# Token sums on one engine, an earlier row of means, and values turned by DMA, in an attention and ternary FFN kernel

## The chip, the cores and the metric

One Trainium2 chip, all 8 of its cores. Each core runs the same program on its own 2048 of the 16384 tokens and exchanges nothing with the others. The metric is the device time in microseconds of the slowest core.

## What is computed

The reference, cut to what matters (H = 16 heads of 128, hidden size 2048):

```
xn = (x - mean(x)) / sqrt(var(x) + 1e-5)
q, k, v = [(xn @ w.T).reshape(b, s, 16, 128) for w in (wq, wk, wv)]
q, k = rope(q), rope(k)                 # angle from the position, per token
scores = einsum('bshd,bstd->bsht', q, k) / sqrt(128)      # heads of one token
attn = einsum('bsht,bstd->bshd', softmax(scores), v)
w_scale = max(mean(abs(weight)), 1e-6)
w_quant = clip(round(weight / w_scale), -1, 1)
a_scale = max(abs(xn), per token)
x_quant = clip(round(xn * 127 / a_scale), -127, 127)
ffn = (x_quant @ w_quant.T) * w_scale * a_scale / 127
out = x + attn.reshape(b, s, 2048) @ wo.T + ffn
```

The attention goes over the 16 heads of each token, not over tokens. The rotation is the same for all heads of a token, so it falls out of q times k and the kernel leaves it out.

## The kernel before

A core takes its 2048 tokens in two halves of 1024 (h = 0, 1), a half in two column groups of 512 (t = 0, 1), and works in transposed form, features on the 128 partitions. TensorE goes through ten stages: projections SQ, SK, SV of half 0, then of half 1, then output projection SO and FFN stage SF of half 0, then SO and SF of half 1. SQ, SK, SV and SO are 32 groups each of 16 accumulated 128x128x512 matmuls (line 569). The attention of half 0 is laid between the groups of stage (1, SQ), that of half 1 between those of (0, SO), one batch of 32 tokens a group.

**A step s of an attention** on TensorE: scores of batch s+2 (line 644); `turn` of batch s: four 128x128 transposes of the weights (line 660) and four of the values (line 663) into one PSUM bank; `mix` of batch s-1 (line 675); then one group of the stage. VectorE takes the row maxima (826), copies the turned bank to `ATV[b % 2]` (842), takes reciprocals (835); ScalarE does the exponentials (1065) and writes the mixed batch (1089); GpSimd normalises the weights (1154).

**Output projection.** For each tile s the residual x is loaded (`xr_load`, line 440), centred with the row of negative means in `BA` by GpSimd (`centre_residual`, 1170) into a buffer `tb`, multiplied with the row `BB`, rounded and clipped by VectorE (854, 857, 859: the quantised tokens `XQ`), and the projection is added to the tile by VectorE (926). In half 0 there is one such buffer `tb`, in half 1 two; centring waits until the buffer's tile is quantised.

**The FFN stage** is a 2x2 block product by Winograd's scheme with seven products of 8 matmuls each (line 618) for each of 8 blocks b, 56 in all, in an order written out by hand (`SEQ`). Products m = 2 and 5 take quantised tokens as they are; 4, 3, 1, 6, 7 take sums of them: x4 = x21 - x11, x3 = x12 - x22, x1 = x11 + x22, x6 = x12' + x1, x7 = x21' + x1 (a prime: already replaced by x3 or x4). VectorE makes x4 (line 872), x1 (877) and x6 (881) in four instructions of 1024 columns each; GpSimd makes x3 (1198) and x7 (1205) in eight of 512. The first blocks are interleaved: m = 2, 5, 4, 3 for b = 0, 1, 2, then (0,1) (1,1) (0,6) (1,6) (0,7) (1,7) (2,1) (2,6) (2,7); then b = 3 to 7 one after another. ScalarE copies m = 2 into an f buffer (`keep_m2`, 1084), three of them, the third in `BA`; VectorE adds to it and scales outputs by the row of y scales in `S` (894, 898, 912, 917, 919), two buffers; GpSimd adds each output to its y tile (1217), and SP stores it.

**Order on the queues.** SP issues loads and stores in one program order. After the FFN factors are stored it loads `BB`, then `S` (both with waits for those stores, as the rows take their buffers), then per tile `xr_load`, from s = 24 on with factor loads between; then `BB` of half 1, and in the stage a factor load per two products (four units of two products ahead), the stores of y, and the residual tiles of half 1. The row of means of half 1 is loaded into `BA` at product (6,6), when b = 5 has left the f buffer there. GpSimd's queue loads the projection weights; VectorE's and GpSimd's work is called at the groups of TensorE (`GROUPS`).

```
if h == 0 and (b, m) == (6, 6):
    e.wait_ge(v_y[2], 6)
    e.wait_ge(v_y[3], 6)
    load_row(BA, NEGMEAN, 1, d_BA)
```

## Time and profile before

| | us |
|---|---|
| median of 3 runs (1206.49 to 1207.9) | 1206.7 |
| the profiled execution | 1206.83 |
| its span, slowest core (core 0; cores 1195.3 to 1205.3) | 1205.3 |
| TensorE busy in matmuls | 1159.3 (96%) |
| VectorE busy | 637.4 (53%) |
| ScalarE busy | 295.7 (25%) |
| GpSimd busy | 474.2 (39%) |

The span goes from the first to the last instruction of the slowest core, and the time of the execution is 1.5 us longer. A wait in the profile is idle time of an engine, put down to the instruction that ended it. In rows of the trace PE is TensorE, DVE VectorE, ACT ScalarE, POOL GpSimd, SPq the issue of DMAs by SyncE; L569 is line 569 of the kernel, and "sc<-R,W" is what an instruction writes and reads. Mean granted clock of the cores' TensorE: 0.989 to 0.997 of full.

### The profile page before, as it was taken

The numbers are of one execution on the slowest core, as the hardware profiler recorded it, in microseconds if no ns is written. First come the engines' busy times: TensorE is split into PE (matmuls) and PEld (weight loads), VectorE is DVE, ScalarE is ACT, GpSimd is POOL, SyncE is SP. The second block draws the span as 40 slices with busy tenths as digits, with TensorE's granted clock in tenths as the row PEclk, the third lists the DMA queues.
The fourth block names the chain that finished last, engine by engine and source line by source line (L and its number), as shares of the span: only waits on it lengthen the run. The fifth ranks groups of instructions, "written<-read, shape, count | busy, mean of one in ns | idle before, by whom it ended". The sixth has DMA issues, their size and how long they took to land.

```text
span 1205.3 us, 19136 instructions; the slowest of 8 cores (1195.3 to 1205.3 us)
## 1 busy us (share of the span) xinstructions
PE 1159.3 (96%) x6172; PEld 557.4 (46%) x6172; DVE 637.4 (53%) x945; ACT 295.7 (25%) x826; POOL 474.2 (39%) x430
## 2 busy tenths in 40 slices
PE   3999999999999999999999999999989989999898
PEld 2444444444445555544444445555534434444343
DVE  5568423434445565423323216788774529878544
ACT  5656300000006666400000005555300000000000
POOL 0010012323223545434443424555584434446744
PEclk9999999999999999999999999999999998999999
DMA  9599779999997676798988986665358899543674
GB/s 250 125 228 241 108 143 213 217 206 207 208 185 147 124 151 139 134 193 183 179 174 173 182 156 123 125 121 127 114 158 241 260 215 210 114 128 118 217 238 166
DMA packets 78209, 209.08 MB, mean 173 GB/s; under 512 B 8352, under 2 KB 8480, under 8 KB 76064
## 3 DMA queue, kind: packets, MB, share of 16 engines
q1 hardware_dynamic: 59680, 140.73, 39.8%
q0 software_dynamic: 18432, 67.12, 37.6%
q8 instruction: 53, 0.87, 0.3%
q14 instruction: 44, 0.36, 0.1%
HBM read 243.43 MB, written 31.49 MB: 228 GB/s over the span
## 4 chain that ended last, share of the span: by engine, by line
PE 87%; DMA 6%; POOL 3%; DVE 2%; issue 2%; SPq 0%; POOLq 0%; DVEq 0%
PE mm L569 71%; PE mm L618 4%; PE sc L618 4%; DMA KV<-x 2%; PE tr L618 2%; DMA BA<-rows 2%; POOL R L1205 1%; PE av L618 1%; PE tr L660 1%; PE av L675 1%; PE tr L663 1%; PE sc L644 1%; POOL KV L1217 1%; DMA W<-wq 1%; DMA out<-KV 1%
## 5 line engine op out<-in xcount | busy, mean ns | idle before, releaser
L569 PE MATMUL mm<-R,W 128*128 128x512 bf16 x4096 | 899.2, 380 | 8.0 <-DVE G L926 7.1
L569 PEld LDWEIGHTS mm<-R,W 128*128 128x128 bf16 x4096 | 398.0, 98 | 476.8 <-issue 12.7
L818 DVE CAST KV<-mm 128x512 bf16<-128x512 f32 x64 | 44.2, 691 | 206.1 <-PE mm L569 206.1
L1045 ACT ACTIVATE KV<-mm 128x512 bf16<-128x512 f32 x64 | 38.2, 597 | 384.3 <-PE mm L569 384.3
L1154 POOL TENSOR_TENSOR G<-G,rsum 128x512 bf16<-128x512 bf16 x64 | 66.2, 1035 | 133.8 <-DVE rsum L835 133.8
L1065 ACT ACTIVATE G<-sc,nmax 128x128 bf16<-128x128 f32 x256 | 90.5, 365 | 109.8 <-DVE nmax L826 107.8
L1217 POOL TENSOR_TENSOR KV<-KV,G 128x512 f32<-128x512 f32 x60 | 80.2, 1337 | 82.7 <-DVE G L912 54.0
L1170 POOL TENSOR_TENSOR G<-KV,BA 128x512 f32<-128x512 f32 x60 | 75.7, 1267 | 37.7 <-DMA KV<-xr 18.8
L854 DVE TENSOR_TENSOR G<-G,BB 128x512 f32<-128x512 f32 x64 | 62.5, 977 | 31.4 <-POOL G L1170 31.0
L618 PE MATMUL sc<-R,W 128*128 128x512 bf16 x288 | 66.7, 379 | 10.4 <-POOL R L1205 7.3
L1140 POOL DMA_DIRECT2D W<-wk x32 | 19.1, 596 | 139.2 <-PE mm L569 135.3
L618 PE MATMUL mm<-R,W 128*128 128x512 bf16 x320 | 73.8, 384 | 0.0
L1140 POOL DMA_DIRECT2D W<-wv x32 | 21.7, 677 | 129.6 <-PE mm L569 126.1
L1140 POOL DMA_DIRECT2D W<-wq x32 | 18.0, 563 | 124.8 <-PE mm L569 89.2
L1084 ACT ACTIVATE G<-sc 128x512 f32<-128x512 f32 x6 | 3.6, 597 | 236.4 <-PE sc L618 236.4
L826 DVE TENSOR_REDUCE nmax<-sc 128x4 f32<-128x512 f32 x64 | 44.0, 688 | 31.6 <-PE sc L644 31.3
L1065 ACT ACTIVATION_READ_ACCUMULATOR G<-sc,nmax 128x1 f32 x256 | 52.0, 203 | 0.0
L618 PEld LDWEIGHTS mm<-R,W 128*128 128x128 bf16 x320 | 31.8, 99 | 39.5 <-issue 3.1
L764 DVE TENSOR_TENSOR R<-G,BB 128x512 bf16<-128x512 f32 x32 | 24.8, 777 | 47.4 <-POOL G L1147 47.4
L618 PEld LDWEIGHTS sc<-R,W 128*128 128x128 bf16 x288 | 28.1, 98 | 46.0 <-issue 13.4
L771 DVE TENSOR_REDUCE S<-G 128x1 f32<-128x1024 f32 x32 | 38.8, 1214 | 17.2 <-DMA G<-wf 17.2
L842 DVE COPY G<-tr 128x1024 bf16<-128x1024 bf16 x64 | 43.6, 681 | 4.6 <-PE tr L663 4.5
(102 smaller groups left out, 1079.1 us busy)
## 6 DMA issues: line engine op xcount, KB each, us to landing
W<-wfq SPq DMA_DIRECT2D x56, 512.0 KB, 5.4
G<-wf SPq DMA_DIRECT2D x48, 512.0 KB, 7.8
KV<-x SPq DMA_DIRECT2D x16, 1024.0 KB, 11.5
W<-wq POOLq DMA_DIRECT2D x32, 512.0 KB, 8.6
W<-wk POOLq DMA_DIRECT2D x32, 512.0 KB, 8.3
W<-wv POOLq DMA_DIRECT2D x32, 512.0 KB, 8.3
W<-wo POOLq DMA_DIRECT2D x32, 512.0 KB, 7.4
KV<-xr SPq DMA_DIRECT2D x60, 256.0 KB, 4.2
```

The costliest lines, as they stand in the source:

```text
L569: m = e.matmul(mm[n % 4][:], W[u % NW][:, c * 128:(c + 1) * 128], mov, start=(c == 0), stop=(c == KC - 1))
L618: r = e.matmul(bank, W[u % NW][:, at:at + 128], mov, start=(c == 0 and m in (1, 2, 5)), stop=(c == 7), skip_group_check=True)
L771: e.tensor_reduce(wacc[:, p:p + 1], wf_buf(p), axis=AX.X, op=ALU.add, apply_absolute_value=True).then_inc(v_wa, 1)
L818: e.tensor_copy(qk_out(h, stg_, ob, t), bank_view(n, stg_)).then_inc(v_ev, 1)
L826: e.tensor_reduce(nmax[:, n % 4, :], sc[b % 2][:].rearrange("p (j c) -> p j c", c=128), axis=AX.X, op=ALU.max, negate=True).then_inc(v_mx, 1)
L842: e.tensor_copy(ATV[b % 2], tr[:]).then_inc(v_tr, 1)
L854: e.tensor_tensor(buf, buf, BB[:, t * 512:(t + 1) * 512], ALU.mult).then_inc(v_dq, 1)
L1065: m = e.activation(Abuf[b % 3][:, j * 128:(j + 1) * 128], sc[b % 2][:, j * 128:(j + 1) * 128], AF.Exp, bias=nmax[:, n % 4, j:j + 1], accum ...
L1140: e.dma_start(out=W[u % NW][:], in_=w_in[stg_][ob]).then_inc(d_w[u % NW], 16)
L1154: e.tensor_tensor(A, A, rsum[:, n % 4, :].unsqueeze(2).to_broadcast([128, 4, 128]), ALU.mult).then_inc(g_norm, 1)
L1170: e.tensor_tensor(tb[s % 2 if h else 0], y_tile(s), BA[:, (s % 2) * 512:(s % 2 + 1) * 512], ALU.add).then_inc(g_d, 1)
L1217: e.tensor_tensor(y_tile(s), y_tile(s), tb[y % 2], ALU.add).then_inc(g_y, 1)
```

## The change

Five edits. The values of half 1 are no longer transposed by TensorE: SP issues one transposing DMA a batch (`turn_values`) into a ring of four buffers, two in the place of the former `ATV[1]` and two in the upper half of `S`; four at the start, then batch s+2 ahead of tile s; `mix` waits for them. So the row `S` of half 0 is loaded only when that attention is over. The tiles of half 0 get a second buffer to quantise, in the lower half of `S`. All token sums are VectorE's, 20 instructions of 1024 columns, at products given by `SUMS_AT`. The f buffers are three for b = 0 to 2 and two from b = 3 on, so that `BA` is free after product (2,7), where the row of means is now loaded.

Cut to the changed lines and the line next to each:

```diff
@@ -63,6 +63,18 @@
     return None if h == 0 else (6, 7, 5)[b]
+def buffer(b):
+    return b if b < 3 else (b - 3) % 2
+def earlier_f(h, b):
+    if b >= 3:
+        return h * 8 + (b - 3 if b < 5 else b - 2)
+    return None if h == 0 else (7, 6, 2)[b]
@@ -153,6 +165,11 @@
 PEAK1_AT = {12 + (5 * k) // 2: 8 + k for k in range(8)}
+_sums = [(m, k) for m in (4, 3, 1, 6, 7) for k in range(4)]
+SUMS_AT = {0: _sums[0:5], 3: _sums[5:6], 4: _sums[6:7], 5: _sums[7:8], 6: _sums[8:9]}
+SUMS_AT.update({7 + i: _sums[9 + 2 * i:11 + 2 * i] for i in range(6)})
@@ -219,7 +236,11 @@
     Abuf = [Gb[:, 512 * i:512 * (i + 1)] for i in range(3)]
     ATV = [Gb[:, 1536 + 1024 * i:1536 + 1024 * (i + 1)] for i in range(2)]
+    AT = [Gb[:, 1536 + 512 * i:1536 + 512 * (i + 1)] for i in range(2)]
+    VT = [Gb[:, 2560:3072], Gb[:, 3072:3584], S[:].bitcast(BF16)[:, 1024:1536],
+          S[:].bitcast(BF16)[:, 1536:2048]]
     wf_late = [G[:, 1792:2816], BA[:]]
@@ -227,6 +248,7 @@
     tb = [G[:, 2816:3328], G[:, 0:512]]
+    tq = [[tb[0], S[:, 0:512]], tb]
@@ -253,6 +275,7 @@
     d_wf = [sem(f"d_wf{i}") for i in range(2)]
+    d_vt = [sem(f"d_vt{i}") for i in range(4)]
     d_q = [sem(f"d_q{i}") for i in range(5)]
@@ -278,8 +301,8 @@
     v_x4 = sem("v_x4")
-    g_x3 = sem("g_x3")
-    g_x7 = sem("g_x7")
+    v_x3 = sem("v_x3")
+    v_x7 = sem("v_x7")
     v_mx = sem("v_mx")
@@ -428,6 +451,23 @@
             factor_store(b, 5, quad[1], 1)
+        def turn_values(b):
+            if b == 0:
+                for g in range(4):
+                    k = INDEX[1, SV, NOB - 1, 1] - g
+                    e.wait_ge(evictor(k), EVICTED[k])
+            if b < 2:
+                e.wait_ge(p_av, NBATCH)
+            elif b == 2:
+                e.wait_ge(d_q[2], 16 * 8)
+                e.wait_ge(d_q[3], 16 * 8)
+            elif b >= 4:
+                e.wait_ge(p_av, NBATCH + b - 3)
+            e.dma_start_transpose(VT[b % 4].rearrange("p (g d) -> p g d", d=128),
+                                  KV3[:, b, 1, :]).then_inc(d_vt[b % 4], 16)
@@ -495,11 +535,12 @@
         load_row(BB, QFACTOR, 0, d_BB)
-        e.wait_ge(d_q[2], 16 * 8)
-        e.wait_ge(d_q[3], 16 * 8)
-        load_row(S, YSCALE, 0, d_S)
+        for b in range(4):
+            turn_values(b)
         for h in range(2):
             for s in range(NBATCH):
+                if h == 0 and 2 <= s and s + 2 < NBATCH:
+                    turn_values(s + 2)
                 if h == 0 or s >= 12:
@@ -507,6 +548,8 @@
                 e.wait_ge(v_xq, NBATCH)
+                e.wait_ge(p_av, 2 * NBATCH)
+                load_row(S, YSCALE, 0, d_S)
                 load_row(BB, QFACTOR, 1, d_BB)
@@ -517,10 +560,10 @@
                         xr_load(1, s)
-                if h == 0 and (b, m) == (6, 6):
-                    e.wait_ge(v_y[2], 6)
-                    e.wait_ge(v_y[3], 6)
+                if h == 0 and (b, m) == (2, 7):
+                    e.wait_ge(v_y[2], 3)
+                    e.wait_ge(v_y[3], 3)
                     load_row(BA, NEGMEAN, 1, d_BA)
@@ -607,8 +650,8 @@
                         2: (v_xq, NBATCH, 2, 1), 5: (v_xq, NBATCH, 2, 18), 4: (v_x4, 8, 1, 1),
-                        3: (g_x3, 8, 1, 1), 1: (v_x1, 8, 1, 1), 6: (v_x6, 8, 1, 1),
-                        7: (g_x7, 8, 1, 1)}[m]
+                        3: (v_x3, 8, 1, 1), 1: (v_x1, 8, 1, 1), 6: (v_x6, 8, 1, 1),
+                        7: (v_x7, 8, 1, 1)}[m]
                     e.wait_ge(key, h * of + each * c + more)
@@ -650,18 +693,19 @@
             e.wait_ge(g_norm, n + 1)
-            if b == 0:
+            if b == 0 and h == 0:
                 for g in range(2):
             for j in range(4):
-                e.transpose(tr[:, j * 128:(j + 1) * 128],
-                            Abuf[b % 3][:, j * 128:(j + 1) * 128], ident[:])
-            for j in range(4):
-                m = e.transpose(tr[:, 512 + j * 128:512 + (j + 1) * 128],
-                                KV3[:, b, 1, j * 128:(j + 1) * 128], ident[:])
+                m = e.transpose(tr[:, j * 128:(j + 1) * 128],
+                                Abuf[b % 3][:, j * 128:(j + 1) * 128], ident[:])
+            if h == 0:
+                for j in range(4):
+                    m = e.transpose(tr[:, 512 + j * 128:512 + (j + 1) * 128],
+                                    KV3[:, b, 1, j * 128:(j + 1) * 128], ident[:])
             m.then_inc(p_tr, 1)
@@ -671,10 +715,12 @@
                 e.wait_ge(v_ws, 1)
+            if h == 1:
+                e.wait_ge(d_vt[b % 4], 16 * (b // 4 + 1))
+            V, A = ((ATV[b % 2][:, 512:], ATV[b % 2]) if h == 0 else (VT[b % 4], AT[b % 2]))
             for j in range(4):
                 m = e.matmul(av[:, j * 128:(j + 1) * 128],
-                             ATV[b % 2][:, 512 + j * 128:512 + (j + 1) * 128],
-                             ATV[b % 2][:, j * 128:(j + 1) * 128],
+                             V[:, j * 128:(j + 1) * 128], A[:, j * 128:(j + 1) * 128],
                              start=True, stop=True)
@@ -839,12 +885,15 @@
                 e.wait_ge(p_av, n - 1)
-            e.tensor_copy(ATV[b % 2], tr[:]).then_inc(v_tr, 1)
+            if h == 0:
+                e.tensor_copy(ATV[b % 2], tr[:]).then_inc(v_tr, 1)
+            else:
+                e.tensor_copy(AT[b % 2], tr[:, 0:512]).then_inc(v_tr, 1)
             n = h * NBATCH + s
-            buf = tb[s % 2 if h else 0]
+            buf = tq[h][s % 2]
             ob, t = s // 2, s % 2
@@ -860,6 +909,7 @@
         def sum_tokens(h, which, k):
@@ -875,8 +925,17 @@
                 e.tensor_tensor(xs[:, X1, c, :], x11, x22, ALU.add).then_inc(v_x1, 2)
+            elif which == 3:
+                if k == 0:
+                    e.wait_ge(v_xq, (h + 1) * NBATCH)
+                e.tensor_tensor(x12, x12, x22, ALU.subtract).then_inc(v_x3, 2)
+            elif which == 7:
+                e.wait_ge(v_x4, 8 * h + 2 * k + 2)
+                e.wait_ge(v_x1, 8 * h + 2 * k + 2)
+                e.tensor_tensor(xs[:, X7, c, :], x21, xs[:, X1, c, :], ALU.add
+                                ).then_inc(v_x7, 2)
             else:
-                e.wait_ge(g_x3, 8 * h + 2 * k + 2)
+                e.wait_ge(v_x3, 8 * h + 2 * k + 2)
                 e.wait_ge(v_x1, 8 * h + 2 * k + 2)
@@ -885,7 +944,7 @@
             A, B = BANKS[b % 3]
-            fb = fbuf[b % 3]
+            fb = fbuf[buffer(b)]
             if m == 2:
@@ -988,14 +1047,9 @@
             else:
-                if ob == 0:
-                    for k in range(4):
-                        sum_tokens(h, 4, k)
                 ffn_out(h, ob)
-                if 3 <= ob < 7:
-                    sum_tokens(h, 1, ob - 3)
-                if 8 <= ob < 12:
-                    sum_tokens(h, 6, ob - 8)
+                for which, k in SUMS_AT.get(ob, ()):
+                    sum_tokens(h, which, k)
@@ -1077,11 +1131,11 @@
                 e.wait_ge(g_d, (h + 1) * NBATCH)
-            p = earlier(h, b)
+            p = earlier_f(h, b)
             if p is not None:
                 e.wait_ge(v_y[3], p + 1)
-            e.activation(fbuf[b % 3], BANKS[b % 3][0], AF.Copy).then_inc(a_c2, 1)
+            e.activation(fbuf[buffer(b)], BANKS[b % 3][0], AF.Copy).then_inc(a_c2, 1)
@@ -1161,13 +1215,16 @@
                 e.wait_ge(d_q[4], 16 * 8)
+            elif h == 0 and s == 1:
+                e.wait_ge(d_q[2], 16 * 8)
+                e.wait_ge(d_q[3], 16 * 8)
             elif h == 0:
-                e.wait_ge(v_xq, s)
+                e.wait_ge(v_xq, s - 1)
             elif h == 1 and s < 2:
                 e.wait_ge(v_xq, n - 1)
-            e.tensor_tensor(tb[s % 2 if h else 0], y_tile(s),
+            e.tensor_tensor(tq[h][s % 2], y_tile(s),
                             BA[:, (s % 2) * 512:(s % 2 + 1) * 512], ALU.add).then_inc(g_d, 1)
@@ -1191,19 +1248,6 @@
                 e.tensor_tensor(q22, q12, csum, ALU.add).then_inc(g_q, 1)
-        def sum_tokens_3(h, c):
-            e.wait_ge(v_xq, h * NBATCH + 2 * c + 18)
-            e.tensor_tensor(xblock(h, 0, 1, c), xblock(h, 0, 1, c), xblock(h, 1, 1, c),
-                            ALU.subtract).then_inc(g_x3, 1)
-        def sum_tokens_7(h, c):
-            e.wait_ge(v_x4, 8 * h + c + 1)
-            e.wait_ge(v_x1, 8 * h + c + 1)
-            e.tensor_tensor(xsum(h, X7, c), xblock(h, 1, 0, c), xsum(h, X1, c), ALU.add
-                            ).then_inc(g_x7, 1)
@@ -1236,16 +1280,8 @@
             if stg_ == SF:
-                if ob == 0:
-                    for c in range(8):
-                        sum_tokens_3(h, c)
                 if SEQ[ob][1] in Y_AT:
                     add_y(h, ob)
-                if 6 <= ob < 12:
-                    sum_tokens_7(h, ob - 6)
-                elif ob == 12:
-                    sum_tokens_7(h, 6)
-                    sum_tokens_7(h, 7)
             u = unit(h, stg_, ob)
```

## Rows read from the trace of the kernel before

**Rows 1.** The chain that ended last, in order of time: start us, us, what
```profile
50.16 310.80 PE mm L569 x1440
```

**Rows 2.** Waits of TensorE over the whole span: us in total, times, longest
```profile
PE sc L618 <- POOL R L1205: 7.3, 6, 1.7
PE mm L569 <- DVE G L926: 7.1, 1, 7.1
PE sc L618 <- DVE R L881: 3.1, 2, 1.6
...
PE av L618 <- DMA W<-wfq: 0.4, 1, 0.4
```

**Rows 3.** Timeline, a step of the second attention: start us, us, engine
```profile
739.63 0.39 PE L660 MATMUL tr<-ident_s,G 128*128 128x128 bf16 x4
...
739.86 0.39 PE L663 MATMUL tr<-ident_s,KV 128*128 128x128 bf16 x4
...
743.98 0.39 PE L660 MATMUL tr<-ident_s,G 128*128 128x128 bf16 x4
```

**Rows 4.** Timeline, the start of the second attention
```profile
714.42 2.88 SPq L448 DMA_DIRECT2D G<-xr  x2
...
730.20 0.69 DVE L818 CAST KV<-mm 128x512 bf16<-128x512 f32 x1 [2.69 <-PE mm L569]
...
731.14 0.38 PE L660 MATMUL tr<-ident_s,G 128*128 128x128 bf16 x4 [0.83 <-DVE KV L818]
...
734.77 1.26 POOL L1170 TENSOR_TENSOR G<-G,BA 128x512 f32<-128x512 f32 x1
...
738.81 1.04 POOL L1154 TENSOR_TENSOR G<-G,rsum 128x512 bf16<-128x512 bf16 x1 [2.79 <-DVE rsum L835]
```

**Rows 5.** DMA issues: five kinds of transfer, KB each, median us to landing
```profile
rows<-colsT SPq DMA_DIRECT2D x4, 4.0 KB, 1.8
...
BB<-rows SPq DMA_DIRECT2D x1, 512.0 KB, 6.2
...
BA<-rows SPq DMA_DIRECT2D x1, 512.0 KB, 20.5
...
W<-wfq SPq DMA_DIRECT2D x56, 512.0 KB, 5.4
...
KV<-xr SPq DMA_DIRECT2D x60, 256.0 KB, 4.2
```

**Rows 6.** Timeline, the first FFN stage: its first product, token sums
```profile
869.59 1.89 PE L618 MATMUL sc<-R,W 128*128 128x512 bf16 x8
...
874.59 5.72 DVE L872 TENSOR_TENSOR R<-R 128x1024 bf16<-128x1024 bf16 x4
...
882.39 0.67 DVE L877 TENSOR_TENSOR R<-R 128x1024 bf16<-128x1024 bf16 x1
...
887.42 0.89 DVE L881 TENSOR_TENSOR R<-R 128x1024 bf16<-128x1024 bf16 x1
```

**Rows 7.** Timeline, end of the first FFN stage, start of the second output projection
```profile
974.52 13.98 PE L569 MATMUL mm<-R,W 128*128 128x512 bf16 x64
...
976.86 1.26 POOL L1217 TENSOR_TENSOR KV<-KV,G 128x512 f32<-128x512 f32 x1 [0.70 <-DVE G L919]
...
990.79 2.47 POOL L1170 TENSOR_TENSOR G<-G,BA 128x512 f32<-128x512 f32 x2 [12.15 <-DMA BA<-rows]
...
995.62 4.85 PE L569 MATMUL mm<-R,W 128*128 128x512 bf16 x11 [7.13 <-DVE G L926]
```

**Rows 8.** Timeline, the second FFN stage: its first and its 22nd product
```profile
1095.09 1.89 PE L618 MATMUL sc<-R,W 128*128 128x512 bf16 x8
...
1138.84 3.40 PE L618 MATMUL sc<-R,W 128*128 128x512 bf16 x15
```

**Rows 9.** Stretches: us, busy PE, PEld, DVE, ACT, POOL, PEclk, DMA share
```profile
735.00:770.00 35.00, 35.00 (x261) 19.83 (x259) 27.64 (x56) 19.86 (x80) 19.66 (x20) 1.00 0.65 122
990.00:1000.00 10.00, 4.38 (x11) 1.61 (x12) 7.19 (x10) 0.00 (x0) 6.03 (x6) 0.55 0.72 180
```

## The prediction

> **What bounds the kernel now.** I read the chain that ended last first. One of its rows is an undisturbed stretch: 1440 projection matmuls in 310.80 us, so 0.2158 us each, and this is the longest piece of the chain [rows 1]. So the reader is to look for TensorE time that needn't be there: idle time, half-clock time after idle time, and removable work. The waits of TensorE name four small ones that the change can touch, 7.3 us for a token sum of GpSimd (line 1205), 3.1 us for one of VectorE (line 881), 7.1 us for an output tile (line 926), and 0.4 us for a factor load, which stays [rows 2]. The timeline tells what each really costs, with the slow clock behind it.
>
> **Value transposes.** In the second attention a step goes from 739.63 to 743.98, 4.35 us, and the four value transposes begin 0.23 us after the four of the weights and take the same 0.22 us before the next group begins [rows 3]. TensorE has no wait in these steps, so a step falls to 4.13 us; 32 x 0.22 = **7.0 us** off. The copy that follows on VectorE halves; it bounds nothing. The first step also waits 0.83 us for the eviction of the last values (730.20 + 0.69 = 730.9), which its transposes no longer read [rows 4]: **0.8 us** off.
>
> **What takes their place.** 32 transposing DMAs of 128 KB on SP's queue. No row has one. Of time on the DMA engines: below, a quarter of the 6.2 us in which a 512 KB row load lands, 1.6 us; above, four 128x128 blocks one after another, each with the 1.8 us in which the smallest store lands, 7.2 us [rows 5]. I take some 2 us, since all 16 engines share it as they share the row load. The issue after step s-1 is used in step s+3, so about 16 us of landing are hidden by the ring; what counts is whether one takes under 4.13 us. The Trainium skill (VectorE: DVE Perf Modes, The three transpose paths) gives 1309 ns for a 128x128 block by DMA, which taken four times in a row is an estimate of 5.2 us and speaks against the change; its page DMA: Bandwidth & Descriptors (Latency and other measured facts) gives 261 GB/s for the non-contiguous case, an estimate of 0.5 us. No run shows either yet; with the second the sum stays as it is.
>
> **The start of that stage** has no cover. The first four transposes wait for the last eviction, 730.9, and the first two residual tiles, issued at 714.42 before, now stand behind them on SP's queue [rows 4]. Values: mix 0 comes at 730.3 + 0.22 + 3.45 + 0.44 = 734.4; landing 1.8 to 6.2 us after the issue gives 732.7 to 737.1, a wait of 0 to 2.7. Tiles: four issues cost between nothing and 4 x 1.44 (two loads in 2.88 us), and a tile lands in 4.2 us, so 735.1 to 740.9 [rows 4, 5]. GpSimd's centring waits for the tile, VectorE's quantising for that, its reciprocal of step 3 stands behind it, and GpSimd's normalising behind that: before, centring began at 734.77 and that normalising at 738.81 ended 5.1 us later [rows 4]. Now 740.2 to 746.0, while the turn of step 3 is due at 742.9: 0 to 3.1 us, mostly the same wait as for the values. If a load behind them took the 20.5 us of the slowest row load, it would be 16 us more. I take **4 us** on, above the middle, because four transfers of unknown length lie ahead of the tile. Later tiles are issued two steps ahead of their quantising, 8 us for a landing of 4.2 [rows 5]: nothing.
>
> **Token sums.** The first FFN stage runs from 869.59 to the first projection at 974.52: 104.9 us for 56 x 8 matmuls, which take 96.7 at 0.2158, so 8.2 lost, 7.8 without the 0.4 wait [rows 1, 2, 6, 7]. The second reaches its 22nd product 43.75 us after its start where 21 x 1.727 = 36.3 would do, 7.5 lost [rows 8]. Why: x4 on VectorE takes 5.72 us for four, 1.43 each, while GpSimd makes x3, and an instruction of the same shape takes 0.67 where GpSimd is idle; later GpSimd does x7 between the additions to y, and TensorE's 7.3 us of waits are for these [rows 2, 6]. Now all 20 sums are VectorE's. From the start of the stage (0): x4 began at 5.0 (874.59) and begins at about 2, an estimate, since the last tile's centring no longer waits for the buffer and x3 doesn't slow its quantising; x4 and the first x3, 5 x 0.67, end at 5.3, and x4 is due at 10.4. From product 6 on I lay 0.89 for a sum, as the x6 beside GpSimd, and 0.75 for an output, an estimate between the two rows of sums [rows 6]: x1 ends at 18.2 (its last block is due at 22.0), x6 at 23.2 (25.5), x7 at 28.2 (28.9). So TensorE doesn't stop, but with 0.7 us left at the narrowest. I take 15.3 - 1 = **14.3 us** off.
>
> The row of y scales for the first half moves behind the attention, as its buffer holds two turned tiles. It is issued when all tiles are quantised, about 2, and the load issued at this place before landed in 6.2: about 8, and it is due at 12.1, when product 6 ends [rows 5]. It costs nothing so; its cover is 4 us. The quantising factors of the second half come behind it and are used 100 us later.
>
> **Row of means.** Before, it was issued at 970 and landed 20.5 us later, with the DMA engines full; GpSimd waits 12.15 us for it, then goes at 990.79, and TensorE waits 7.13 and restarts at 995.62 with 11 matmuls in 4.85 us, half speed, the mean granted clock being 0.55 from 990 to 1000, so for most of it the lower level of 1.2 GHz, after 7 us in which TensorE did nothing [rows 5, 7, 9]. The stage from 974.52 to 1095.09 takes 120.6 against 512 x 0.2158 = 110.5 [rows 7, 8]. Now the row is loaded after product (2,7), some 55 us sooner. Next late is the last addition to y, 976.86 + 1.26 = 978.1; from the start of centring to TensorE's restart it took 995.62 - 990.79 = 4.8, so the first bank is free at 982.9, and TensorE needs it at 974.52 + 13.8 = 988.3 [rows 7]. **10.1 us** off. Queued behind the early load on SP are factor loads; four units are ahead, 13.8 us, against a landing of 5.4, and the row ahead of them adds 6 [rows 5]. Nothing. Two f buffers instead of three: b is written when b-2 is done, seven products before; nothing.
>
> **The sum.** 7.0 + 0.8 + 15.3 + 10.1 = 33.2 off; 4 + 1 on. The profiled execution took 1206.8 (span 1205.3) and the median is 1206.7, so 0.1 lies between: 1206.8 - 28.2 = 1178.6, **1178.5 us** against the median. Its own bounds are 1173.5 (no wait at the start, none in the sums) and 1184.
>
> **Rivals.**
> First, the slower one: the transposes don't keep pace. Its place is every step of the second attention, its price 32 x (P - 4.13) on the forecast, P being the time of one; it decides from P = 4.13 + 28.2 / 32 = 5.0 us. At the upper bound of 7.2 us this is 98 us, 1277. For it: no row shows such a transfer. Against it: a plain transfer four times as large lands in 6.2 us [rows 5], and the DMA engines are 0.65 busy in this stage [rows 9]. By the skill's 5.2 us (VectorE: DVE Perf Modes, The three transpose paths) it would be 1214. Chance 0.09.
> Second, the start stalls long, as if behind a 20.5 us landing: 16 more, 1195. That landing was measured where the DMA engines were full; here they are not [rows 9]. Chance 0.07.
> Third, VectorE is late in the first FFN stage: if the row of y scales takes 20.5 us, output 6 comes at 22 instead of 12.4, all sums behind it shift by 9.6, and x7, 28.2, ends 8.9 after it is due, with nearly 1 of slow clock behind it, an estimate: 1188. The nearest load says 6.2. Chance 0.12.
> Fourth, the early row of means wins nothing: stores of y or residual tiles, all in full DMA queues around 970, stop the second output projection as long: 10.1 back, 1189. Against: the waits name the row alone. Chance 0.08.
>
> **The numbers.** Forecast 0.64, rivals 0.09, 0.07, 0.12, 0.08. A range of 1171 to 1192 holds the forecast and the third and fourth rival, 0.8 with what strays; the second and the slower one are left out. A measurement of this kernel can tell some 0.2% (2.4 us) from no change. Faster 0.89 (all but the first rival, part of which could be near zero), same 0.02, slower 0.09.
>
> **What would show it.** Right: no waits of TensorE on token sums, none on line 926; the second attention's step at 4.13 us; a wait of a few us in its first three steps; four L872 sums near 0.67 each. Wrong: a TensorE wait on a turned value in every step, VectorE waiting for the y scales with sums behind it, or TensorE idle near 985 for another cause.

## The result, and the profile after

The changed kernel takes 0.9895 of the time before (95% interval 0.9876 to 0.9915), 12.7 us less of 1207.3 where 28.2 less were forecast. Its profiled execution took 1195.0 us; its slowest core, core 2, spans 1193.5 us. Only executions are compared in which both halves of the chip ran undisturbed.

I cut each core's timeline at the same four instructions (the first transpose of the second attention, the first FFN product, the first projection after it, the first product of the second FFN stage) and at the end of the last product. Medians of the eight cores, in us:

| | second attention, (0,SO) | first FFN stage | (1,SO) | second FFN stage |
|---|---|---|---|---|
| before | 138.4 | 104.3 | 118.8 | 103.9 |
| changed | 144.5 | 100.5 | 110.5 | 98.4 |
| forecast, from the same cuts | 135.4 | 97.0 | 110.5 | 96.9 |

The forecast row is the row of before less the gains and plus the losses of the prediction, with its 1 us of loss in the sums split evenly between the two FFN stages; for (1,SO) it is the forecast length itself. Three stages became shorter, one by what was forecast and two by less; the one with the second attention became 6.1 us longer instead of some 3 us shorter. That is most of the miss.

The waits of TensorE over the changed span, core 2 (as in [rows 2]: total us, times, longest):

```profile
PE mm L661 <- DMA W<-wfq: 3.8, 3, 1.8
PE tr L703 <- DVE G L891: 2.7, 1, 2.7
PE sc L661 <- DVE R L935: 2.4, 4, 0.6
PE av L722 <- ACT R L1143: 1.8, 2, 1.5
...
PE av L661 <- DMA W<-wfq: 1.5, 1, 1.5
PE av L722 <- DMA G<-KV: 1.3, 1, 1.3
```

The waits of [rows 2] on a sum of GpSimd and on the output tile are gone. In their place stand waits for factor loads, 5.3 us in all on this core (0 to 0.4 in the first FFN stage before), for VectorE's copy of the turned weights (L703), for a turned value (the last row), for a sum of VectorE that is late by 0.6 us (L935), and for ScalarE's mixed batch.

**A step of the second attention**, changed kernel, core 2, timeline:

```profile
782.81 0.69 DVE L903 TENSOR_TENSOR S<-S,BB 128x512 f32<-128x512 f32 x1 [1.01 <-POOL S L1227]
...
783.28 0.39 PE L687 MATMUL sc<-KV,R 128*128 128x128 bf16 x4
...
784.49 0.17 DVE L881 RECIPROCAL rsum<-sums 128x4 f32<-128x4 f32 x1
...
784.81 1.03 POOL L1208 TENSOR_TENSOR G<-G,rsum 128x512 bf16<-128x512 bf16 x1 [1.58 <-DVE rsum L881]
785.15 0.68 DVE L872 TENSOR_REDUCE nmax<-sc 128x4 f32<-128x512 f32 x1
...
785.82 1.25 POOL L1227 TENSOR_TENSOR G<-KV,BA 128x512 f32<-128x512 f32 x1
...
787.17 0.69 DVE L903 TENSOR_TENSOR G<-G,BB 128x512 f32<-128x512 f32 x1 [1.01 <-POOL G L1227]
...
787.42 0.61 ACT L1143 ACTIVATE R<-av 128x512 bf16<-128x512 f32 x1
...
787.60 0.39 PE L687 MATMUL sc<-KV,R 128*128 128x128 bf16 x4
...
788.27 0.38 PE L722 MATMUL av<-G,S 128*128 128x128 bf16 x4
```

From one step to the next it is 783.28 to 787.60, 4.3 us, though the value transposes are gone and TensorE has 4.13 us of work. The reader should follow the circle: VectorE quantises (L903 at 782.81, L906, L908), takes the reciprocal (L881, 784.49), GpSimd normalises (784.81), centres the next tile (785.82), and only then VectorE quantises again, at 787.17, having stood idle for 1.01 us at GpSimd's centring: 4.36 us round. The circle reaches TensorE by the row maxima, which follow on VectorE (L872, 785.15): ScalarE's exponentials wait for them, its mixed batch (L1143) comes behind the exponentials and ends at 788.03, and `mix` (L722) starts 0.24 us later, as the buffer that it writes is free only then. So each step holds TensorE for some 0.2 us in front of `mix`, too short a gap for the list of waits. On most cores the steps right after the start still go at 4.12 us. Of the 27 steps from the fifth on, 13 to 21 take over 4.3 us, by core, and all that these 27 lose against 4.12 comes to between 3.8 and 6.1 us.

SP's queue shows the same pace from 784.38 to 836.78, 52.4 us for twelve intervals between transposing DMAs. Before, the circle was there too, hidden by TensorE's own 4.35 [rows 3]. Timeline of the kernel before, core 0:

```profile
784.76 0.69 DVE L854 TENSOR_TENSOR G<-G,BB 128x512 f32<-128x512 f32 x1
...
786.76 1.03 POOL L1154 TENSOR_TENSOR G<-G,rsum 128x512 bf16<-128x512 bf16 x1 [1.57 <-DVE rsum L835]
...
787.77 1.26 POOL L1170 TENSOR_TENSOR G<-KV,BA 128x512 f32<-128x512 f32 x1
...
789.13 0.69 DVE L854 TENSOR_TENSOR G<-G,BB 128x512 f32<-128x512 f32 x1
```

Normalising, centring and quantising follow each other without a gap here too, 4.37 us from one quantising to the next. But `mix` began 1.57 us after the end of ScalarE's mixed batch, so TensorE didn't feel it.

**The start of that stage**, same core:

```profile
729.73 0.39 PE L703 MATMUL tr<-ident_s,G 128*128 128x128 bf16 x4
...
730.75 2.61 SPq L469 DMA_TRANSPOSE G<-KV  x2
...
733.51 3.23 SPq L469 DMA_TRANSPOSE S<-KV  x2
...
736.78 1.39 SPq L488 DMA_DIRECT2D G<-xr  x2
...
739.47 0.38 PE L722 MATMUL av<-G 128*128 128x128 bf16 x4 [1.33 <-DMA G<-KV]
...
741.33 1.26 POOL L1227 TENSOR_TENSOR G<-G,BA 128x512 f32<-128x512 f32 x1 [6.96 <-DMA G<-xr]
...
746.33 0.48 PE L703 MATMUL tr<-ident_s,G 128*128 128x128 bf16 x4 [2.75 <-DVE G L891]
...
748.30 0.59 PE L722 MATMUL av<-G,S 128*128 128x128 bf16 x4 [1.48 <-ACT R L1143]
...
748.68 5.90 PE L612 MATMUL mm<-R,W 128*128 128x512 bf16 x16
```

Four issues of transposing DMAs hold SP from 730.75 to 736.74; the two residual tiles go out at 736.78 and GpSimd waits 6.96 us for the first. TensorE waits 1.33 us for the first turned value, 2.75 to turn the weights of step 3 (the row names VectorE's copy of the turn before, L891, which has to empty the PSUM bank; that copy and the normalising of these weights, 744.82, both stand behind the quantising of the first tile), 1.48 for a mixed batch, and then does 16 matmuls in 5.90 us where the next step's take 3.62. The window on them shows a granted clock of 0.60, so mostly the lower of the two levels, 1.2 GHz; in the 8.6 us before them, with TensorE busy for 4.37, it had been 0.88 (columns: stretch, length, busy us of PE, PEld, DVE, ACT and POOL with counts, granted clock, DMA share, GB/s):

```profile
740.00:748.60 8.60, 4.37 (x28) 2.22 (x27) 4.34 (x10) 2.48 (x10) 4.06 (x4) 0.88 0.55 139
748.70:754.50 5.80, 5.80 (x20) 2.17 (x19) 4.16 (x10) 2.48 (x10) 3.22 (x3) 0.60 0.77 155
754.50:770.00 15.50, 15.50 (x109) 8.46 (x108) 10.88 (x24) 8.85 (x39) 9.19 (x10) 1.00 0.75 132
```

Step 4 begins at 754.42, 24.7 us after the first turn; four steps of 4.13, less the 0.23 by which the scores stand ahead of the first turn, would have made 16.3. So the start costs 8.4 us on this core, and 6.9 to 9.1 over the eight.

The transposing DMAs in the changed kernel's list of DMA issues (the last number is us to landing):

```profile
G<-KV SPq DMA_TRANSPOSE x16, 4.2
S<-KV SPq DMA_TRANSPOSE x16, 4.8
```

The DMA share in the steady part of the stage, from the windows of the same core (columns as in the table just above, the share is the last but one):

```profile
785.00:835.00 50.00, 49.28 (x319) 25.80 (x318) 35.68 (x80) 28.31 (x116) 29.58 (x30) 1.00 0.95 150
```

The share was 0.53 to 0.66 before over the eight cores in this window (0.65 in [rows 9]), and is 0.86 to 0.99 now. The mean rise, 0.35 of 50 us over 11.5 transposes, makes **1.5 us** of all sixteen engines for each. Of the 0.35, 0.24 is the time of the packets below 512 B that the transposes brought, 1.1 us for each; in the other 0.10 the remaining packets took longer than before.

**The other stages.** The row of means is issued at 918.97 instead of 970.12, and the second output projection is one unbroken piece of the chain, where before there was a wait of 7.13 us with slow matmuls behind it [rows 7]. The row of that piece in the chain of the changed kernel, core 2 (start, length):

```profile
978.86 110.51 PE mm L612 x512
```

The sums answer to [rows 6]: in the timeline four of them take 2.48 us instead of 5.72.

```profile
878.52 2.48 DVE L922 TENSOR_TENSOR R<-R 128x1024 bf16<-128x1024 bf16 x4
```

Product (0,7) of the second FFN stage waits twice 0.61 us for x7, as it does in the first stage; the first of the two in the timeline of the second:

```profile
1118.46 0.59 PE L661 MATMUL sc<-R,W 128*128 128x512 bf16 x2 [0.61 <-DVE R L935]
```

In the first FFN stage, the timeline of SP's queue and TensorE at the row of means, same core:

```profile
918.97 0.36 SPq L408 DMA_DIRECT2D BA<-rows  x1
919.44 1.95 SPq L476 DMA_DIRECT2D W<-wfq  x2
...
921.80 2.08 SPq L495 DMA_DIRECT2D out<-KV  x2
...
930.03 1.89 PE L661 MATMUL mm<-R,W 128*128 128x512 bf16 x8 [1.75 <-DMA W<-wfq]
...
932.69 0.96 SPq L495 DMA_DIRECT2D out<-KV  x2
...
934.74 0.89 SPq L476 DMA_DIRECT2D W<-wfq  x2
```

Two things come together. TensorE waits 1.75 us, until 930.03, for the factor load at 919.44: it stands straight behind the row, and landed 10.4 us after its issue; the two after it took 11.9 and 10.5, where 5.4 was usual [rows 5]. Then SP, after two stores of y, stands until 932.69 at the next store, which waits for one of them to land; the next factor loads are behind it in the queue (934.74), and TensorE waits again for the first of them, 1.30 us, until 941.86. Over the eight cores the waits around the first of these instants add up to 7.1 us and those around the second to 6.7. No run takes the one away without the other.

### The profile page after: what moved, and what is told of

Its sections match the earlier page's. It is cut to its first block, busy times and chain, and to the rows that moved or that the text cites. A ratio compares the mean times of both kernels' runs of the same rounds, so it can differ in the third digit from the quotient of the medians.

```text
span 1193.5 us, 18844 instructions; the slowest of 8 cores (1186.1 to 1193.5 us)
## 1 busy us (share of the span) xinstructions
PE 1147.1 (96%) x5956; PEld 550.0 (46%) x6044; DVE 636.5 (53%) x961; ACT 295.7 (25%) x826; POOL 431.4 (36%) x398
## 2 busy tenths in 40 slices
DMA packets 95615, 213.25 MB, mean 179 GB/s; under 512 B 25760, under 2 KB 25888, under 8 KB 93472
## 4 chain that ended last, share of the span: by engine, by line
PE 78%; DMA 7%; DVE 5%; issue 5%; POOL 3%; SPq 1%; DVEq 0%; ACT 0%; POOLq 0%; ACTq 0%
PE mm L612 65%; PE mm L661 4%; PE sc L661 3%; DMA KV<-x 2%; PE tr L661 2%; DMA out<-KV 2%; PE av L661 1%; POOL S L1227 1%; POOL G L1227 1%; DMA W<-wfq 1%; DMA W<-wq 1%; PE av L722 1%; DVE S L903 1%; DVE G L903 1%; PE tr L703 1%
## 5 line engine op out<-in xcount | busy, mean ns | idle before, releaser
L903 DVE TENSOR_TENSOR G<-G,BB 128x512 f32<-128x512 f32 x48 | 49.6, 1034 | 36.3 <-POOL G L1227 36.2
L1227 POOL TENSOR_TENSOR G<-KV,BA 128x512 f32<-128x512 f32 x45 | 56.7, 1268 | 26.6 <-DMA KV<-xr 14.3
L872 DVE TENSOR_REDUCE nmax<-sc 128x4 f32<-128x512 f32 x64 | 43.7, 683 | 18.1 <-PE sc L687 17.9
L810 DVE TENSOR_TENSOR R<-G,BB 128x512 bf16<-128x512 f32 x32 | 24.7, 776 | 48.0 <-POOL G L1201 48.0
L764 DVE BATCH_NORM_STATS2 stats<-KV 128x6 f32<-128x512 f32 x64 | 39.9, 680 | 9.6 <-DMA KV<-x 9.6
```

Of the source, the lines that this page charges most:

```text
L764: e.bn_stats(stats[:, a % 4, c * 6:(c + 1) * 6], xsub(a)[:, c * 512:(c + 1) * 512]).then_inc(v_st, 1)
L872: e.tensor_reduce(nmax[:, n % 4, :], sc[b % 2][:].rearrange("p (j c) -> p j c", c=128), axis=AX.X, op=ALU.max, negate=True).then_inc(v_mx, 1)
L903: e.tensor_tensor(buf, buf, BB[:, t * 512:(t + 1) * 512], ALU.mult).then_inc(v_dq, 1)
L1227: e.tensor_tensor(tq[h][s % 2], y_tile(s), BA[:, (s % 2) * 512:(s % 2 + 1) * 512], ALU.add).then_inc(g_d, 1)
```

## The experiments

Ratios are to the kernel before on the same chip, with 95% intervals, and differences in us between variants are worked out from them. They go by the slowest core of each execution. Stage times are medians over eight cores of the one profiled execution, cut as above. Where the two differ, the change of the mean span of the eight cores ("the mean core") is given too, each variant set against the kernel before on the same chip. The unchanged part of the code is that of the changed kernel unless said.

### Value transposes back on TensorE

```diff
-        for b in range(4):
-            turn_values(b)
...
-            if h == 0:
-                for j in range(4):
...
+            for j in range(4):
...
-                e.tensor_copy(AT[b % 2], tr[:, 0:512]).then_inc(v_tr, 1)
+            e.tensor_copy(ATV[b % 2], tr[:]).then_inc(v_tr, 1)
```

> The changed kernel, with the value transposes of half 1 back on TensorE and no transposing DMAs; all other edits stay. Theory: the loop of quantising, reciprocal, normalising and centring (4.36 us a step) made the DMA turn worth nothing in the steady state, and its queue cost 8 us at the start of the stage, so this is faster than the changed kernel: step 4.35 us, start stall gone, about 1186 to 1188 us. Rival: the turn by DMA gave its 7 us and the loss is elsewhere: then this is slower than the changed kernel, about 1199.

Measured: 0.9871 (0.9844 to 0.9899), 2.9 us faster than the changed kernel by the ratios, whose intervals overlap, and not slower. The stage takes 138.4 us as before, the other three 100.0, 110.5 and 98.4. So the turn by DMA cost 6.1 us of its stage, on every core 5.2 us or more. The whole kernel shows less of it; 1.6 us is that the stage began later in this execution, from stages that no edit touches. The mean core is 4.9 us faster. The rival, which had it slower by 4, is out.

### The turn by DMA alone

```diff
-                if h == 0 and (b, m) == (2, 7):
+                if h == 0 and (b, m) == (6, 6):
...
+                if ob == 0:
+                    for c in range(8):
+                        sum_tokens_3(h, c)
```

(and the other sums as before the change.)

> The DMA turn nearly alone: the changed kernel with the sums on both engines and the row of means at product (6,6) as before (the second quantising buffer stays). Theory: the stage with the second attention takes 144 to 145 us against 138.4 before, all others as before: 6 us slower than the kernel before, about 1213. Rival: the two undone edits interact with it, and it is within 2 us of the kernel before.

Measured: 1.0030 (1.0017 to 1.0043), 3.6 us slower than before. Stages 144.6, 105.7, 118.5, 104.0: the loss stands where theory had it, with 1.4 us more in the first FFN stage. The total is 2.4 us smaller than expected. The mean core is 4.9 us slower, nearer to the stages: before, the slowest core was further from the mean. So the turn by DMA alone makes the kernel slower.

### Tiles ahead of the first transposing DMAs

```diff
+        xr_load(0, 0)
+        xr_load(0, 1)
         for b in range(4):
             turn_values(b)
...
-                if h == 0 or s >= 12:
+                if h == 0 and s >= 2 or s >= 12:
                     xr_load(h, s)
```

> The changed kernel, the first two residual tiles issued ahead of the first four transposing DMAs instead of behind them. Theory: of the 8 us lost in the first four steps, all but the wait for the first turned value (about 1.3) came from the two tiles standing behind four issues: about 6 us faster than the changed kernel, 1188 to 1190. Rival: the transfers of the values themselves are what is late: no change, 1194.

Measured: 0.9844 (0.9822 to 0.9867), 6.2 us faster than the changed kernel, and 138.5 us for the stage. The place on the queue was the larger part. What remains differs by core (137.4 to 144.7); on the slowest, core 5, it is the value, in the timeline:

```profile
731.66 4.09 SPq L469 DMA_TRANSPOSE G<-KV  x2
...
740.64 0.58 PE L724 MATMUL av<-G 128*128 128x128 bf16 x4 [5.72 <-DMA G<-KV]
```

5.72 us for a turned value, which landed 8.8 us after its issue there; over all 32 on that core the landing goes from 2.4 to 8.8 us.

### Centring ahead of normalising

```diff
                 s = 2 * ob + t
+                if stg_ == SO and s >= 4:
+                    centre_residual(h, s)
                 if s + 2 < NBATCH:
                     norm(ATT_STAGE[h, stg_], s + 2)
...
-                centre_residual(h, s)
+                if h == 1 or s < 4:
+                    centre_residual(h, s)
```

> The changed kernel, with GpSimd centring tile s before it normalises the weights of batch s+2, from step 4 of half 0 on; nothing else. Theory: this breaks the loop, the step falls from 4.36 to 4.13 us and the kernel gains about 4 to 6 us, 1189. Rival one: the turned values or the DMA engines (0.82 busy) set the step: it stays at 4.36. Rival two: VectorE is full: it stays as well, and VectorE shows no idle time.

A miss: 0.9928 (0.9909 to 0.9948), 4 us slower than the changed kernel by the ratios, the stage at 146.8 us. The circle is cut: 11 to 15 of the 31 steps take 4.12 us, spread over the whole stage. But two other things came between them: VectorE's quantising operation now runs beside GpSimd's centring and takes longer, and GpSimd stands at tiles that aren't there yet. Timeline, core 4:

```profile
803.30 2.15 DVE L903 TENSOR_TENSOR S<-S,BB 128x512 f32<-128x512 f32 x1
803.61 1.28 POOL L1227 TENSOR_TENSOR G<-KV,BA 128x512 f32<-128x512 f32 x1
...
810.88 1.27 POOL L1227 TENSOR_TENSOR S<-KV,BA 128x512 f32<-128x512 f32 x1 [3.10 <-DMA KV<-xr]
```

The same operation takes 0.69 us in the changed kernel's step above, where GpSimd has ended its centring by then. With the tiles ahead as well:

> Both: tiles ahead of the first transposing DMAs, and centring ahead of normalising from step 4. Theory: the two gains add, about 10 to 12 us faster than the changed kernel, 1183 to 1185, the step at 4.13. Rival: they overlap, since a stage with a stall at its start has slack that the loop eats: 1188.

Measured: 0.9868 (0.9849 to 0.9887): 3.2 us better than the changed kernel where the tiles alone give 6.2. Expected were 10 to 12 us, so this misses as well. This edit tests the circle badly, since it moves work as well as cutting it.

### The reciprocal one operation sooner

```diff
             e.tensor_scalar(buf, buf, MAGIC, -MAGIC, ALU.add, ALU.add).then_inc(v_dq, 1)
+            if between is not None:
+                between()
             e.wait_ge(v_dq, 2 * n + 2)
```

(`between` is VectorE's reciprocal of batch s+2, `row_scale(1, s + 2)`.)

> The variant with the tiles first, and in half 0 VectorE's reciprocal of batch s+2 stands ahead of the last of the three quantising operations instead of behind it. Loop theory: the loop of 4.36 us is 0.4 to 0.5 shorter, so TensorE sets the step again at 4.13 us and the kernel gains some 4 to 5 us on the variant with the tiles first, about 1183. Rival, that the DMA turn or VectorE as a whole sets the step: no change, 1188.

Measured: 0.9800 (0.9770 to 0.9829), 5.3 us faster than with the tiles alone; the stage takes 133.2 us. Timeline, core 2:

```profile
786.38 0.69 DVE L905 TENSOR_TENSOR S<-S,BB 128x512 f32<-128x512 f32 x1 [0.70 <-POOL S L1233]
...
787.51 0.17 DVE L883 RECIPROCAL rsum<-sums 128x4 f32<-128x4 f32 x1
...
787.84 1.19 POOL L1214 TENSOR_TENSOR G<-G,rsum 128x512 bf16<-128x512 bf16 x1 [1.03 <-DVE rsum L883]
...
788.13 0.39 PE L689 MATMUL sc<-KV,R 128*128 128x128 bf16 x4
...
789.13 1.26 POOL L1233 TENSOR_TENSOR G<-KV,BA 128x512 f32<-128x512 f32 x1
...
790.50 0.69 DVE L905 TENSOR_TENSOR G<-G,BB 128x512 f32<-128x512 f32 x1 [0.78 <-POOL G L1233]
...
792.26 0.39 PE L689 MATMUL sc<-KV,R 128*128 128x128 bf16 x4
```

TensorE's steps are 788.13 to 792.26, 4.13 us. The reciprocal follows quantising's first operation by 1.13 us instead of 1.68. GpSimd's 1.19 us for the normalising and 0.78 us of idle time ahead of L905 show that the circle still goes round, with little to spare. `mix` now starts 1.12 us after the end of ScalarE's mixed batch, where it was 0.25, so TensorE no longer waits for it. The DMA share here is 0.93, and the step is at 4.13 all the same, so neither the DMA engines nor VectorE held the 4.36. This is the evidence that decides.

The same edit in the kernel before:

> The kernel before, and in half 0 the reciprocal ahead of the last quantising operation. Loop theory: before, TensorE's own 4.35 us a step and the loop's 4.36 were nearly equal, so shortening the loop alone gives nothing: same, within 1 us. Rival: the loop held the step already before: faster by 1 us or more.

Measured: 1.0002 (0.9992 to 1.0012), the stage at 138.4. Before, TensorE's work hid the circle.

### Values of the first four batches turned by TensorE

```diff
-        for b in range(4):
-            turn_values(b)
...
-            if h == 0:
+            if h == 0 or b < 4:
                 for j in range(4):
```

> The changed kernel with the early reciprocal, and the values of the first four batches of half 1 turned by TensorE, so that no transposing DMA and no tile stands at the start of the stage; from batch 4 on the turn is by DMA. Theory: no stall at the start (8 us less than the changed kernel) and the step at 4.13 us (another 4 to 5): about 1180. Rival: if the step stays at 4.36 it is 1186.

Measured: 0.9814 (0.9797 to 0.9831); the stage takes 132.6 us, 11.9 less than in the changed kernel, which is both losses together. The total, some 1185 by the ratio, is 5 us above the expectation and near the rival's 1186, but the steps take 4.12 us, so it isn't the rival's cause. It is level with the variant above, which starts with a wait for values of 0 to 3 us; of this the stages ahead account for 1.5 to 2.5 us (the first turn at 732.5 us, against 731.0 and 730.0).

### One quantising buffer

```diff
-    tq = [[tb[0], S[:, 0:512]], tb]
+    tq = [[tb[0], tb[0]], tb]
...
-                e.wait_ge(v_xq, s - 1)
+                e.wait_ge(v_xq, s)
```

(in the variant with tiles first and early reciprocal.)

> The variant with tiles first and the early reciprocal, with one quantising buffer in half 0 as before. Theory: the loop through GpSimd already puts centring behind the previous quantising, so the buffer gives next to nothing in the steps; the last tile is quantised about 1 us later and x4 begins later, but is not yet due: within 1 us of that variant (ratio 0.980). Rival: the second buffer is what lets the step fall to 4.13: then the step is back at 4.36 and this is 5 us slower.

Measured: 0.9806 (0.9782 to 0.9831), the same as with two; stages 132.9 and 100.3 against 133.2 and 100.7. The second buffer bought nothing: centring waited for the reciprocal's circle, not for the buffer.

### The row of means late, with the transposes on TensorE

```diff
-                if h == 0 and (b, m) == (2, 7):
+                if h == 0 and (b, m) == (6, 6):
```

> The variant with the value transposes on TensorE, and the row of means loaded at product (6,6) as before the change. Theory: the early row is worth the whole stall of the second output projection, 10 us, less 2 to 4 us of waits on factor loads that it causes in the first FFN stage: 6 to 8 us slower than that variant, about 1197, with a TensorE wait of 7 us on the output tile. Rival: the stall would have gone anyway, with the sums off GpSimd: no change, 1190.

Measured: 0.9904 (0.9887 to 0.9922), 4 us slower than with the row early where 6 to 8 were expected; the mean core is 6.6 us slower. Stages 138.4, 98.4, 119.9, 98.4: the second output projection is back to what it was (waits of TensorE, slowest core),

```profile
PE mm L608 <- DVE G L975: 7.0, 1, 7.0
```

and the first FFN stage is 1.6 us shorter than with the early row (100.0). So the early row wins 9.4 us and costs 1.6 in the first FFN stage in the median core, more on some.

### The sums on both engines, with the transposes on TensorE

```diff
-SUMS_AT = {0: _sums[0:5], 3: _sums[5:6], 4: _sums[6:7], 5: _sums[7:8], 6: _sums[8:9]}
+SUMS_AT = {0: [(4, k) for k in range(4)]}
+SUMS_AT.update({3 + k: [(1, k)] for k in range(4)})
+SUMS_AT.update({8 + k: [(6, k)] for k in range(4)})
...
+                if ob == 0:
+                    for c in range(8):
+                        sum_tokens_3(h, c)
```

> The variant with the value transposes on TensorE, and x3 and x7 made by GpSimd in eight instructions each as before the change. Theory: each FFN stage loses some 6.5 us again, 1203, with TensorE waits on line 1205's sum. Rival: the second quantising buffer did part of it, or the waits on factor loads hide it: 3 to 6 us slower only.

Measured: 0.9924 (0.9905 to 0.9944), 6.4 us slower by the slowest core and 9.4 in the mean core; the FFN stages take 103.8 and 104.4 against 100.0 and 98.4. The wait on a sum of GpSimd is back, among the waits of TensorE on the slowest core:

```profile
PE sc L657 <- POOL R L1252: 7.1, 6, 1.7
```

The sums are worth 6.0 us in the second stage, and 3.8 in the first, where factor loads come late in either case.

### Sums sooner and the row in two halves

```diff
-SUMS_AT = {0: _sums[0:5], 3: _sums[5:6], 4: _sums[6:7], 5: _sums[7:8], 6: _sums[8:9]}
+SUMS_AT = {0: _sums[0:8]}
+SUMS_AT.update({3 + i: _sums[8 + i:9 + i] for i in range(4)})
...
                 load_row(BB, QFACTOR, 1, d_BB)
+                load_half(BA, NEGMEAN, 1, 1, d_BA)
...
-                    load_row(BA, NEGMEAN, 1, d_BA)
+                    load_half(BA, NEGMEAN, 1, 0, d_BA)
```

(The other sums are spread over products 7 to 12.)

> The variant with tiles first and the early reciprocal, with the sums one or two products sooner (all x4 and x3 at product 0, x1 at 3 to 6) and the row of means loaded in two halves, the upper one ahead of the FFN stage, where the DMA engines are half idle. Theory: the two 0.6 us waits on x7 go in each FFN stage (1.2 us each) and the waits on factor loads shrink by 1 to 2 us: the second FFN stage takes 97.2 instead of 98.4 us and the kernel is 3 to 4 us faster than that variant, about 1180. Rival: x4 is due before the sums that now stand ahead of the outputs are done, or the second half in the first stage costs as much: no gain.

Measured: 0.9767 (0.9743 to 0.9792), the fastest kernel of the study, 28 us below the one before and some 4 below the variant with the early reciprocal, as expected. The FFN stages take 96.7 and 96.9 us, and 56 products are 96.7 at 0.2158 a matmul [rows 1]: next to nothing is lost in them any more. The second stage, which has no row of means in it, gives 1.5 us, and that is the sums alone; the first gives 4.0, and this run doesn't tell how much of the other 2.5 is the halved row. Waits of TensorE on its slowest core:

```profile
PE av L733 <- DMA G<-KV: 4.6, 1, 4.6
```

What is left is the first turned value, 4.6 us on this core.

## Why the prediction was right or wrong

**Value transposes, 7.0 us off: this step failed.** I wrote that TensorE had no wait in these steps, "so a step falls to 4.13 us". The premise was true and the conclusion wrong: a second circle, through VectorE and GpSimd, had the same length within 0.01 us. TensorE's waits can't show it, since an engine that is itself the bound doesn't wait. The changed kernel's step went to 4.36 once the first steps' slack was used, which gave back some 4 of the 7.0 us, and 0.55 us off the circle brought the 4.13. In the kernel before I should have looked at GpSimd: each normalising waits for the reciprocal, each centring starts at its end, and each quantising starts as the centring ends.

**The start of the stage, 4 us on: mis-sized.** The mechanism (values late, two tiles behind four issues, normalising behind them) is the one the timeline shows, with VectorE's copy of the turned bank behind them as well, and the early tiles took 6.2 us off. The sum of waits and slow clock is 8.4 us, twice what I took: an issue is 1.19 us and more (5.99 us for four, a little above my upper bound of 5.8), a wait in one engine delayed two more, and the 2.3 us of slow clock behind them wasn't in the sum.

**What takes their place: right.** The transposes keep pace; one adds 1.5 us to the DMA engines' work, where I took some 2, a guess between bounds of 1.6 and 7.2. Neither estimate from the Trainium skill's pages came out: 5.2 us (VectorE: DVE Perf Modes, The three transpose paths) is far too much for four blocks in one transfer, and 0.5 us (DMA: Bandwidth & Descriptors, Latency and other measured facts) is a third of the 1.5, and half of the 1.1 us that a transpose's own packets take. The slower rival fell with that. Queued behind, landings of residual tiles went from 4.2 to 5.0 us.

**The first turn's wait for the eviction, 0.8 off: right,** the turn comes straight behind the scores (729.50, 729.73).

**Token sums, 14.3 us off: right in kind, 3 us too large.** The second stage gave 5.5 us (6.0 by the undo) where 7.5 less 0.5 were forecast; the first gave 3.8, or 5.9 in the variant with the row of means late (104.3 to 98.4), where 7.8 less 0.5 were: my schedule of VectorE left x7 0.7 us of slack, and it was 0.6 us late twice. L940 and L935 take up to 1.75 us beside GpSimd's additions, where I laid 0.89. So "no waits of TensorE on token sums" didn't come true, and VectorE was late in a small way, but not by the third rival's cause: the y scales came in time.

**Row of means, 10.1 us off: right in its stage,** which takes the 110.5 us forecast on every core but for 0.2. The median core had 8.3 to lose there, core 0, from which I read, the 10.1. But "Nothing" for the factor loads behind it was wrong. I set a landing of 5.4 and 6 for the row against a cover of 13.8 us. The landings, 10.4 to 11.9, were about as forecast, but the cover wasn't there: SP came to the load at 919.44 only 8.8 us before TensorE was due at it (928.28), as each y store ahead of it in the queue waits for GpSimd's addition or for an earlier store to land. In the kernel before, too, these loads, from the fifth on, had between 7.2 and 13.8 us. It costs 1.6 us between the two variants, and the waits on factor loads come to between 0.2 and 5.3 us on a core.

**Sum.** Of 15.5 us missing: 9.1 in the second attention (some 4 the circle, some 4 the start), 3.5 in the first FFN stage, 1.5 in the second, and the rest is mostly core 0's larger stall at the row of means. The measured time, 1195, is what the second rival had, but by coincidence: its stall of 16 us more at the start didn't come, the start cost 4 more than forecast. My chances gave too little to a bound that only appears once the visible one is removed; no rival named one in the attention.

## What to carry to other kernels

When work is taken from the engine that sets the pace, work out the period of every circle through the other engines first, from one start of an instruction to its next; a circle that equals the visible bound looks like slack nowhere. In an in-order queue, count what a new transfer stands ahead of, the waits of those entries included: the same two tile loads cost 6 us behind four transposing DMAs and next to nothing ahead of them in the median core, though on one core the turned value then came 5.7 us late. Cut the timeline into stages on all cores: it showed -8, -6, -4 and +6 us inside a total of -13.

## What the runs showed of the hardware

A transposing DMA of 128x512 bf16 within SBUF holds SP's queue for 1.19 us (2.5 at most), lands in 2.4 to 8.8 us (median 4.5), and adds 1.5 us to the work of the sixteen DMA engines, 1.1 of it its own packets. Its 128 KB go in some 544 packets: the count of packets rose from 78209 to 95615 with 32 of them, nearly all below 512 B. At a DMA share of 0.86 to 0.99 TensorE still waited for no weights in the stage, and for a turned value only at its start.

VectorE's sums took 0.62 us each in a row where the timeline has no GpSimd operation beside them (four in 2.48), and up to 1.75 us beside GpSimd's additions. A quantising operation of 0.69 us took 2.15 beside GpSimd's centring. At the start of the second attention, behind 8.6 us in which TensorE was busy for 4.37, sixteen matmuls ran at a granted clock of 0.60 in the mean, and took 5.90 us instead of 3.62.
